# One more embedding table looked up by one-hot matmul instead of by gather, in a DLRM tower kernel

**Trace summary.** How to read it: one execution, slowest core, us unless ns; L and a number is a source line. 1 busy time by engine, 2 the same in 40 slices (tenths; PEclk the granted TensorE clock), 3 DMA queues, 4 the chain that set the end, 5 groups by cost and what they waited for, 6 DMA issues and landing times.

```text
span 108.6 us, 2414 instructions
## 1 busy us (share of the span) xinstructions
PE 101.5 (93%) x948; PEld 82.5 (76%) x948; DVE 75.6 (70%) x125; ACT 70.9 (65%) x138; POOL 68.5 (63%) x84
## 2 busy tenths in 40 slices
PE   4999999999999999999998999989989699899991
PEld 4597677686866867768867999958979399788960
DVE  2399999999999999999804289991486410369101
ACT  4299899999999999999924556680339002337210
POOL 3786877877778887777977787777868740000000
PEclk9999999999999999999999999999999999999999
DMA  2978853658668786799721212111222110000000
GB/s 42 360 286 257 311 222 117 269 117 264 223 211 229 195 245 250 202 323 351 296 60 50 57 48 53 50 48 48 54 48 54 48 48 0 0 6 0 0 0 1
DMA packets 6282, 14.78 MB, mean 136 GB/s; under 512 B 1840, under 2 KB 1973, under 8 KB 6272
## 3 DMA queue, kind: packets, MB, share of 16 engines
q1 hardware_dynamic: 4330, 10.68, 28.2%
q0 software_dynamic: 1920, 3.94, 14.5%
q10 hardware_dynamic: 22, 0.02, 0.1%
HBM read 14.64 MB, written 0.00 MB: 135 GB/s over the span
## 4 chain that ended last, share of the span: by engine, by line
POOL 58%; PE 19%; issue 16%; DMA 4%; ACT 1%; DVE 0%; DVEq 0%; POOLq 0%
POOL gath L380 44%; POOL table L380 10%; PE bank L735 5%; PE bank L720 5%; POOL rest L385 4%; PE gram L694 4%; DMA table<-in_tbl,idx 2%; DMA idx<-in_ids_cols 2%; PE bank L730 2%; PE bank L709 2%; PE bank L679 1%; DVE h2w L603 0%; PE bank L740 0%; ACT xT L526 0%; ACT y_rows L515 0%
## 5 line engine op out<-in xcount | busy, mean ns | idle before, releaser
L380 POOL DMA_INDIRECT gath<-in_tbl,idx x45 | 48.2, 1070 | 14.3 <-issue 10.1
L669 PE MATMUL bank<-onehot,parts 128*128 128x512 f32 x176 | 44.2, 404 | 0.0
L669 PEld LDWEIGHTS bank<-onehot,parts 128*128 128x128 f32 x176 | 33.1, 193 | 7.7 <-issue 0.7
L558 DVE TENSOR_TENSOR onehot<-gram,row 128x1536 fp32r<-128x1536 f32 x22 | 37.8, 1750 | 1.6 <-PE gram L652 1.6
L694 PEld LDWEIGHTS gram<-xT 128*64 128x64 f32 x512 | 15.3, 138 | 2.5 <-ACT xT L523 1.1
L694 PE MATMUL gram<-xT 128*64 128x54 f32 x512 | 16.0, 223 | 1.1 <-ACT xT L523 0.7
L380 POOL DMA_INDIRECT table<-in_tbl,idx x15 | 14.2, 948 | 4.4 <-issue 3.4
L483 ACT ACTIVATE onehot<-distance 128x512 fp32r<-128x512 f32 x22 | 13.9, 632 | 0.7
L550 DVE TENSOR_TENSOR parts<-table,parts 128x1024 fp32r<-128x1024 f32 (+1 forms) x12 | 13.5, 1126 | 0.0
L466 ACT CAST parts<-table 128x1024 fp32r<-128x1024 f32 (+1 forms) x12 | 11.6, 970 | 2.8 <-DMA table<-in_tbl 2.1
L479 ACT ACTIVATE distance<-ids_bc,minus_row 128x512 f32<-128x512 int32 x18 | 12.9, 714 | 0.0
(11 more groups left out here) (45 smaller groups left out, 78.7 us busy)
## 6 DMA issues: line engine op xcount, KB each, us to landing
table<-in_tbl SPq DMA_DIRECT2D x11, 512.0 KB, 5.1
ids_bc<-in_ids_rows SPq DMA_DIRECT2D x9, 256.0 KB, 4.2
wp<-in_w_pairs SPq DMA_DIRECT2D x1, 768.0 KB, 7.0
gath<-in_tbl,idx POOLq DMA_INDIRECT x45, 4.3
w_sb<-in_w SPq DMA_DIRECT2D x1, 512.0 KB, 8.0
dense_qj<-in_dense_qj SPq DMA_DIRECT2D x1, 256.0 KB, 6.8
denseT<-in_dense_t SPq DMA_DIRECT2D x1, 256.0 KB, 4.4
wd<-in_w_dense_a SPq DMA_DIRECT2D x1, 256.0 KB, 4.7
```

The lines of the kernel that those rows point to most:

```text
L380: nc.gpsimd.indirect_dma_start(gathered(t, s), None, tables[GATHERED[s]], bass.IndirectOffsetOnAxis(idx[:, t * TABLES + GATHERED[s]:t * TA ...
L558: nc.vector.tensor_tensor(onehot[:, i % 2, c, :], bcast_bank(i, "vector").unsqueeze(1).broadcast_to([P, len(chunks), BATCH]), row[:, c].un ...
L669: last = nc.tensor.matmul(dst, parts[:, i % 2, part, c * DIM:(c + 1) * DIM], onehot[:, i % 2, c, :], start=(c == 0 and part == 0), stop=(c ...
```

**Starting point.**

| what | value |
|---|---|
| median time | 111.96 us |
| profiled execution, time / span | 110.39 us / 108.6 us |
| TensorE matmul busy | 101.5 us (93%) |
| VectorE busy | 75.6 us (70%) |
| ScalarE busy | 70.9 us (65%) |
| GpSimd busy | 68.5 us (63%) |
| granted TensorE clock | 1.00 |
| busy from 20 to 54 us, of 34.0: TensorE / VectorE / ScalarE | 34.0 / 33.8 / 33.2 us |
| TensorE busy from 54 to 62, 62 to 80, 80 to 108.6 us | 7.32, 17.25, 24.47 us |
| gathers in the chain that ended last | 54% of the span |

**Reference program.**

```python
ids = [randint((512,), 0, v) for v in [1250, 1000, 1250, 125000, 12500, ...]]   # shape (512, 26)
e = jnp.stack([tbl_0[ids[:, 0]], ..., tbl_25[ids[:, 25]]], axis=1)             # (512, 26, 128)
combined = jnp.concatenate([dense[:, None, :], e], axis=1)                     # (512, 27, 128)
interactions = jnp.einsum('bfd,bgd->bfg', combined, combined)
z = jnp.concatenate([dense, interactions[:, iu, ju]], axis=1)                  # iu < ju: 351 pairs
h = jnp.concatenate([z, dense], axis=1)
h = jnp.maximum(h @ W_top1 + b_top1, 0.0)     # 607 -> 512
h = jnp.maximum(h @ W_top2 + b_top2, 0.0)     # 512 -> 256
y = h @ W_top3                                # 256 -> 1
```

**Change tried.** Table 0, of 1250 rows, goes from the gathered tables to the one-hot ones, as the fifth of twelve, padded to ten chunks; fourteen tables are gathered. Of its ten chunks ScalarE marks three and VectorE seven. Two more groups stand behind the last one-hot table, so that all of tile 1 is transposed before the first gram. Tile 3's rows are gathered into tile 0's place, once the last group of tile 0 is transposed. The last group of tile 3 stands between the two halves of tile 2's layer 1. The two dense weight blocks are summed in place, and ids_in shares a buffer with ids_bc. GpSimd writes two more small row-number tiles at the start.

```diff
-ONEHOT = [1, 6, 7, 10, 13, 15, 16, 21, 22, 24, 25]
+ONEHOT = [1, 6, 7, 10, 0, 13, 15, 16, 21, 22, 24, 25]
 GATHERED = [t for t in range(TABLES) if t not in ONEHOT]
 NOH, NG = len(ONEHOT), len(GATHERED)
-CHUNKS = 8
-PADDED_ROWS = P * CHUNKS
+CHUNKS = [-(-ROWS[t] // P) for t in ONEHOT]
+CHUNKS = [n + n % 2 for n in CHUNKS]
+WIDTHS = sorted(set(CHUNKS))
+MOST = max(CHUNKS)
...
-GROUP_BEHIND = {1: 1, 3: 1, 5: 1, 7: 1, 8: 1, 9: 1}
+GROUP_BEHIND = {1: 1, 3: 1, 5: 1, 7: 1, 8: 1, 9: 1, 11: 2}
...
-SCALAR_CHUNKS = 1
+SCALAR_CHUNKS = {8: (1, 1), 10: (1, 2)}
...
+def scalar_chunks(i, half):
+
+    return sum(sum(SCALAR_CHUNKS[CHUNKS[k]]) for k in range(i)) + sum(SCALAR_CHUNKS[CHUNKS[i]][:half + 1])
...
-    steps += gram(0, 0) + take(1) + gram(0, 1) + take(1) + gram(0, 2) + gram(0, 3) + [("sum",)]
-    steps += moves(0) + grams(1)
+    steps += grams(0) + [("sum",)] + moves(0) + grams(1)
     steps += moves(1) + layer1(0) + take(4) + [("layer2", 0)] + grams(2)
-    steps += take(2) + moves(2) + layer1(1) + take(1) + [("layer2", 1)] + layer1(2) + take(1)
-    steps += [("group_rest", *steps[-1][1:])] + grams(3) + moves(3)
+    steps += take(2) + moves(2) + layer1(1) + take(1) + [("layer2", 1)] + layer1(2)[:2] + take(1)
+    steps += [("group_rest", *steps[-1][1:])] + layer1(2)[2:] + grams(3) + moves(3)
...
-        ids_in = sb("ids_in", [NOH, BATCH], I32)
...
+        ids_in = ids_bc[0:NOH, 1, :]
+        onehot = sb("onehot", [P, 2, MOST, BATCH], F32R)
...
-            if t < LATE_TILE:
-                return gath[:, t, s, :]
-            return table[:, s // CHUNKS, s % CHUNKS * DIM:(s % CHUNKS + 1) * DIM]
+            return gath[:, t % LATE_TILE, s, :]
...
-                sp.dma_start(table[:, i % 3, :], tables[ONEHOT[i]].rearrange("(p c) d -> p (c d)", c=CHUNKS)
+                sp.dma_start(table[:, i % 3, 0:CHUNKS[i] * DIM],
+                             tables[ONEHOT[i]].rearrange("(p c) d -> p (c d)", c=CHUNKS[i])
...
+            for n in WIDTHS:
+                nc.gpsimd.iota(row[n][:], [[1, n]], base=0, channel_multiplier=n,
+                               allow_small_or_imprecise_dtypes=True).then_inc(row_ready, 1)
+                nc.gpsimd.iota(minus_row[n][:], [[-1, n]], base=0, channel_multiplier=-n,
...
-                    pool.wait_ge(parts_ready, cast_number(NOH, 0))
+                    pool.wait_ge(bank_full, USE[("group", 0, len(GROUPS) - 1)] + 1)
...
-            n = CHUNKS // HALVES
+        def half_chunks(i, half):
+
+            n = CHUNKS[i] // HALVES
+            by_scalar = SCALAR_CHUNKS[CHUNKS[i]][half]
             chunks = list(range(half * n, half * n + n))
-            return chunks[:n - SCALAR_CHUNKS], chunks[n - SCALAR_CHUNKS:]
+            return chunks[:n - by_scalar], chunks[n - by_scalar:]
...
-            dve.wait_ge(row_ready, 1)
+            nc.vector.tensor_copy(ids_r[:], ids_in).then_inc(ids_rounded, 1)
+            dve.wait_ge(row_ready, len(WIDTHS))
...
-                    for c in range(CHUNKS):
-                        if c % (CHUNKS // HALVES) == 0:
-                            half = HALVES * i + c // (CHUNKS // HALVES)
-                            pe.wait_ge(onehots_ready["scalar"], SCALAR_CHUNKS * (half + 1))
-                            pe.wait_ge(onehots_ready["vector"], half + 1)
-                            piece = c // (CHUNKS // HALVES)
-                            if piece < cast_pieces(i):
-                                pe.wait_ge(parts_ready, cast_number(i, piece) + 1)
+                    for c in range(CHUNKS[i]):
+                        if c % (CHUNKS[i] // HALVES) == 0:
+                            half = c // (CHUNKS[i] // HALVES)
+                            pe.wait_ge(onehots_ready["scalar"], scalar_chunks(i, half))
+                            pe.wait_ge(onehots_ready["vector"], HALVES * i + half + 1)
+                            if half < cast_pieces(i):
+                                pe.wait_ge(parts_ready, cast_number(i, half) + 1)
                         for part in range(PARTS):
                             last = nc.tensor.matmul(dst, parts[:, i % 2, part, c * DIM:(c + 1) * DIM],
                                                     onehot[:, i % 2, c, :],
                                                     start=(c == 0 and part == 0),
-                                                    stop=(c == CHUNKS - 1 and part == PARTS - 1))
+                                                    stop=(c == CHUNKS[i] - 1 and part == PARTS - 1))
...
-                    if n == 0:
-
-                        wait_evicted("scalar", [s for s in EVICTIONS["scalar"] if early_group(s)][-1])
+                    if t == 0 and u // 2 == EARLY_REGION:
+
+                        for engine, evictions in EVICTIONS.items():
+                            early = [s for s in evictions if early_group(s)]
+                            if early:
+                                wait_evicted(engine, early[-1])
...
```

More of the change, by code:

```diff
@@ L233, in build @@
         idx = sb("idx", [P, TILES * TABLES], I32)
-        ids_in = sb("ids_in", [NOH, BATCH], I32)
         ids_r = sb("ids_r", [NOH, BATCH], F32R)
         pick = sb("pick", [NOH, NOH], F32R)
-        row = sb("row", [P, CHUNKS])
-        minus_row = sb("minus_row", [P, CHUNKS])
+        row = {n: sb(f"row{n}", [P, n]) for n in WIDTHS}
+        minus_row = {n: sb(f"minus_row{n}", [P, n]) for n in WIDTHS}
         ident = sb("ident", [P, P])
@@ L243, in build @@
         xT = sb("xT", [P, TILES, QUADS, 4, SLOTS])
-        table = sb("table", [P, 3, CHUNKS * DIM])
-        parts = sb("parts", [P, 2, PARTS, CHUNKS * DIM], F32R)
+        table = sb("table", [P, 3, MOST * DIM])
+        parts = sb("parts", [P, 2, PARTS, MOST * DIM], F32R)
         distance = sb("distance", [P, 2, BATCH])
         ids_bc = sb("ids_bc", [P, 2, BATCH], I32)
-        onehot = sb("onehot", [P, 2, CHUNKS, BATCH], F32R)
+        ids_in = ids_bc[0:NOH, 1, :]
+        onehot = sb("onehot", [P, 2, MOST, BATCH], F32R)
         overlaid = sb("overlaid", [P, VECTORS + SINGLES], I32)
@@ L252, in build @@
         wp = sb("wp", [P, BLOCKS, H1])
-        wd = sb("wd", [P, 3, H1])
+        wd = sb("wd", [P, 2, H1])
         denseT = sb("denseT", [P, BATCH])
@@ L330, in load_table @@
                     sp.wait_ge(parts_ready, cast_number(i - 2, 0))
-                sp.dma_start(table[:, i % 3, :], tables[ONEHOT[i]].rearrange("(p c) d -> p (c d)", c=CHUNKS)
+                sp.dma_start(table[:, i % 3, 0:CHUNKS[i] * DIM],
+                             tables[ONEHOT[i]].rearrange("(p c) d -> p (c d)", c=CHUNKS[i])
                              ).then_inc(table_loaded[i], 16)
             def spread_ids(i):
+                if i == SCALAR_SPREADS + 1:
+                    sp.wait_ge(ids_rounded, 1)
                 if i >= SCALAR_SPREADS + 2:
-                    sp.wait_ge(onehots_ready["scalar"], HALVES * SCALAR_CHUNKS * (i - 1))
+                    sp.wait_ge(onehots_ready["scalar"], scalar_chunks(i - 2, 1))
                 sp.dma_start(ids_bc[:, i % 2, :], ids_rows[i:i + 1, :].broadcast_to([P, BATCH])
@@ L367, in _ @@
                                     pattern=[[-1, P]], channel_multiplier=1).then_inc(ident_ready, 1)
[L368 to L371, removed]
+            for n in WIDTHS:
+                nc.gpsimd.iota(row[n][:], [[1, n]], base=0, channel_multiplier=n,
+                               allow_small_or_imprecise_dtypes=True).then_inc(row_ready, 1)
+                nc.gpsimd.iota(minus_row[n][:], [[-1, n]], base=0, channel_multiplier=-n,
+                               allow_small_or_imprecise_dtypes=True).then_inc(minus_row_ready, 1)
             pool.wait_ge(idx_loaded, 16)
@@ L406, in scalar_ids @@
             return bcast_bank(i, "scalar") if i < SCALAR_SPREADS else ids_bc[:, i % 2, :]
-        def half_chunks(half):
-            n = CHUNKS // HALVES
+        def half_chunks(i, half):
+            n = CHUNKS[i] // HALVES
+            by_scalar = SCALAR_CHUNKS[CHUNKS[i]][half]
             chunks = list(range(half * n, half * n + n))
-            return chunks[:n - SCALAR_CHUNKS], chunks[n - SCALAR_CHUNKS:]
+            return chunks[:n - by_scalar], chunks[n - by_scalar:]
         def cast_columns(i, piece):
-            n = CHUNKS * DIM // cast_pieces(i)
+            n = CHUNKS[i] * DIM // cast_pieces(i)
             return slice(piece * n, piece * n + n)
@@ L452, in _ @@
         def _(act):
-            act.dma_start(ids_in[:], ids_rows).then_inc(ids_loaded, 16)
+            act.dma_start(ids_in, ids_rows).then_inc(ids_loaded, 16)
             act.wait_ge(warm_zeroed, 1)
             nc.scalar.activation(warm[:, 1:2], warm[:, 0:1], ACT.Abs)
-            act.wait_ge(minus_row_ready, 1)
+            act.wait_ge(minus_row_ready, len(WIDTHS))
             for s in STEPS:
@@ L473, in _ @@
                             act.wait_ge(ids_bc_loaded[i], 16)
-                    for k, c in enumerate(half_chunks(half)[1]):
```

(21 more changed lines are left out.)

**Outcome.** Slower: a run takes 1.3% more time than it did.

The kernel with the change takes 111.79 us (median; 111.6 to 112.2 in 10 runs), the kernel before 110.7 us in the same measurement. The ratio is 1.0126, with a 95% interval from 1.0104 to 1.0149. Counted from about 110.4 us, on which that ratio rests, this is 1.4 us slower (1.1 to 1.6). Some runs of before, about 112 us long, are left out of the ratio; the median of the shorter first measurement, 111.96 us, was one of them. The profiled execution took 111.57 us, with a span of 109.8 us against 108.6 us.

What follows compares the result with a forecast made beforehand. The prediction took TensorE as nearly full beside GpSimd's gathers, and TensorE and VectorE as full in the one-hot stage. Its terms, 5.3 - 0.5 - 1.4 - 0.5 = +2.9 us, on 111.96 us gave 114.9 us, range 113.0 to 116.6 us.

Steps and rivals of the forecast that it cites:

- The main cause of the loss: One-hot stage, TensorE and VectorE both full: the added ten-chunk table lengthens it by 5.2 to 5.4 us.
- The gathers: GpSimd, four gathers of about 1.25 us fewer: tile 3's rows land earlier and TensorE's 1.4 us wait goes.
- The prediction's rival: GpSimd's gathers set the end, full engines absorb the table in slack: about 108.5 us; chance 0.07 for over 2% faster.
- The transposes: TensorE: four transposes go, saving about 0.5 us and at most 0.66 us.
- the last term: TensorE: moved groups cost the same elsewhere, and their new places cover one other wait of about 0.5 us.

**Why the prediction was wrong.**

The prediction was 114.9 us, 2.9 us over the then known median of 111.96 us, with a range from 113.0 to 116.6 us. The measured time is 111.79 us. Of the 3.1 us between them, 1.6 us is the level that was counted from (111.96 us, where the measured ratio rests on about 110.4 us), and 1.5 us is the change itself: the direction was right, slower, but the change costs 1.4 us (ratio 1.0126, 1.0104 to 1.0149), about half of the 2.9 us.

**The main cause of the loss, as forecast: the table is added to a stage in which the engines are all full.** The prediction counted 5.2 to 5.4 us for the ten-chunk table in the one-hot stage. In the trace after, it occupies TensorE for 5.16 us, VectorE for 5.3 and ScalarE for 5.0 us, and the first gram starts 5.0 us later (62.55 instead of 57.52 us). With the new table alone, in the old order of steps, the kernel took 3.0 us more than before. None of the engines pays for the table alone. With five of VectorE's seven marks of the table left out, TensorE stayed full and the kernel took 111.75 us, as the changed one does. With 16 of the table's 20 matmuls left out instead, TensorE waited 3.0 us for VectorE, and with both left out it waited 2.6 us for ScalarE; these two kernels took 112.8 and 112.93 us, of which about 1.6 us is a slower TensorE clock behind the waits. The prediction named two of the full engines; ScalarE, busy for 33.2 of the 34.0 us from 20 to 54 us before, is the third.

**The gathers: the size about right, the reason only one of two.** The prediction gave four gathers fewer only the 1.4 us that TensorE had waited for gathered rows, and not the 5 us that they occupy GpSimd. The kernel before without those four gathers took 1.5 us less (1.3 to 1.7). The chain of waits of before had 54% of the span in gathers, because the last thing waited for was one that landed at 85.2 us; TensorE's own work was only that 1.5 us behind. The prediction's rival, in which the gathers set the end, falls with this run; its 108.5 us is also not what its own term gives, since four gathers of 1.25 us off 111.96 us are 107.0 us. But in the changed kernel the wait has a second reason to go. TensorE itself arrives later: it transposes tile 3's first two groups from 82.70 us on and the third at 87.20 us, where before their rows were there by 80.09 and 85.36 us; the fourth stands at 92 us in both, with no wait. By these numbers the added table's 5 us would have covered the wait with fifteen gathered tables too. That is an estimate from the two traces; no run has the added table and all the gathers.

**The transposes: about right.** 0.5 us were counted for four transposes fewer. Two places in the trace where one goes show 0.11 us each (with the new table in the old order, the stretch from the first gram to layer 1 took 8.84 us instead of 8.95, and a last group in the one-hot stage takes 0.19 us to the next table instead of 0.30), which makes four about 0.4 us.

**The step that failed is the last term: "their new places cover one other wait of about 0.5 us".** The new order is worth 1.6 us, the difference between the changed kernel (ratio 1.0126) and the one with the new table in the old order (1.0272). And it does not cover the only wait of 0.5 us among the rows that the prediction points at: that one, for ScalarE's eviction of layer 1's output, is still there, with 0.43 us. What went is the wait of 0.68 us ahead of the first gram, for the eviction of the last one-hot tables, behind which two groups' transposes now run; the wait ahead of the last gram, for the eviction of the last group, behind which half of layer 1 runs (0.46 us before, 0.35 us with the new table in the old order); and 0.28 us that the first gram lost by being cut in three (7.88 instead of 7.60 us). The first of these waits stood in the rows, with 0.7 us, and was not counted. These three make 1.3 us; by the distances in the traces the order is worth 1.2 us up to layer 1 and 0.4 us ahead of the last gram, and the 0.3 us between was not taken apart.

The sum with measured terms: the table alone +3.0 us, the order -1.6 us, together +1.4 us. Within the first term, the kernel with the new table in the old order lags behind the one before by 5.16 us at the first gram (62.68 against 57.52 us), by 5.05 us at layer 1 (71.52 against 66.47), by 3.22 us behind the two waits for rows (89.13 against 85.91) and by 3.00 us at the last gram (95.89 against 92.89). So the vanished waits gave 1.8 us here, 0.4 us more than their own length: the steps around the wait of 0.38 us are shorter by 0.57 us without it, and those around the wait of 1.07 us by 1.25 us. The prediction's 5.3 - 0.5 - 1.4 = 3.4 us for this part is 0.4 us too high, and its term for the order 1.1 us too small.

**A saving can be waited away.** In the kernel before, the new order alone gave only 0.4 us (109.92 us, ratio 0.996): TensorE reached layer 1 1.4 us earlier, then waited 3.0 instead of 1.4 us for tile 3's rows. In the changed kernel, where TensorE comes 5 us later and the rows some 4 us earlier (GpSimd starts its last gather at 82.6 instead of 86.8 us), no such wait stands in the way, and the order gave its whole 1.6 us. Which of the two let it through was not separated.

The Trainium skill, in "Perfetto Trace Analysis", section "Optimization Strategy", advises to take the gaps on the engine that matters, within a regime, and to find what ends each. This case's traces agree: what the change saved lay in TensorE's waits behind the one-hot stage, 1.4 us for rows and 1.2 us for evictions into xT, and around them.

**What to carry to other kernels.**

When a chain of waits runs through one engine and another is nearly full beside it, making the first faster is worth about what the second one waits for it: 1.5 us here for 5 us of gathers. Work moved into a stage where the engines are full costs its whole length there, so look at every engine of that stage first. Work added ahead of a wait also makes that wait shorter, as faster gathers would. List all waits of the limiting engine near the places where steps move, one by one, and ask of each whether what it saves reaches the end or is waited away at a later landing.

**What was not expected of the hardware.**

Less work for TensorE made the kernel slower. With 16 matmuls left out, TensorE stood idle for 0.33, 0.96 and 1.68 us around one table, and over the next 5.41 us its granted clock was 0.68 on average, part of it at 1.2 instead of 2.4 GHz; the 16 matmuls of the next table took 5.48 instead of 3.92 us. From 36.17 us on, with TensorE busy again, the clock is back at 1.00. With the marks left out too it came again, at 0.69, behind idle times of 0.54 and 2.07 us. All four runs of each of these two kernels show a mean granted clock of 0.985 over the whole run. In the changed kernel, whose TensorE has no idle time there, the clock is 1.00, and its runs show 0.997 to 1.00. The Trainium skill, "TensorE: Matmul & The Clock Gate", section "What's actually happening", describes this direction: the slow clock is the default, and activity releases it. The traces here agree, with these numbers.
